# Value spreading by transfers from the third group on, with new instruction orders, in a fused patch, attention and expert kernel

## The diff under test

For groups 2 to 7 the four masked multiplications are replaced by four transfers from `vt` to `vs`, issued by SyncE at written places among the weight loads. Each moves 32 partitions, 512 pieces of 64 bytes in all. Each parity of the group has a semaphore of its own, and TensorE's `context` and VectorE's `values` wait for it. Groups 0 and 1 keep the multiplications, both now on ScalarE. The orders of all five engines are written anew: patches and attention steps stand in other places, and splits of weights move between ScalarE, VectorE and POOL. The amount of work for TensorE is the same.

```diff
+SPREAD_FROM = 2
 SP_ORDER = """
-w.0-5 x.4 w.6-7 x.5 w.8 x.6 w.9 x.7 w.10-11 b2 w.12-47
+w.0-4 x.4 w.5 x.5 w.6-7 x.6 w.8-9 x.7 w.10-11 b2 w.12-20 v.2-3 w.21-25 v.4-5 w.26-33 v.6-7 w.34-47
 PE_ORDER = """
-patch.0.0-5 setup patch.1.0-1 setupv patch.1.2-5 hnt.0 patch.2.0-1 proj.0 patch.2.2 hnt.1 patch.2.3-4 proj.1
-patch.2.5 patch.3.0 keys.0 patch.3.1-5 scores.0 patch.4.0 keys.1 patch.4.1-5 probs.0 patch.5.0 hnt.2 patch.5.1-3
...
+patch.0.0-5 setup patch.1.0-1 setupv hnt.0 patch.1.2-4 proj.0 patch.1.5 patch.2.0-5 patch.3.0-1 hnt.1 patch.3.2-3
+proj.1 patch.3.4 keys.0 hnt.2 patch.3.5 patch.4.0-2 scores.0 patch.4.3-5 keys.1 patch.5.0-4 probs.0 patch.5.5
+scores.1 hnt.3 patch.6.0 context.0 patch.6.1-3 probs.1 patch.6.4-5 patch.7.0 context.1 proj.2 x2t.0 patch.7.1-5
+x2t.1 proj.3 up.0.0-1 keys.2 up.0.2-3 scores.2 up.0.4-5 keys.3 up.0.6-7 down.0.0 up.1.0 scores.3 down.0.1 up.1.1
+probs.2 down.0.2 probs.3 up.1.2 context.2 hnt.4 context.3 down.0.3 up.1.3 down.0.4 up.1.4 down.0.5 up.1.5 x2t.2
...
 ACT_ORDER = """
-hi.0.0-2 hnt.0 squares.0 hnt.1 root.0 squares.1 hi.0.3 hi.1.0 root.1 queries.0 values.1 hi.1.1-2 exp.0 queries.1
...
+hnt.0 hi.0.0 squares.0 hi.0.1 values.0 hi.0.2 root.0 hnt.1 hi.0.3 hi.1.0-1 squares.1 hi.1.2 queries.0 root.1 hi.1.3
...
 DVE_ORDER = """
-position resid.0 stats.0 norm.0 setupv setupw resid.1 stats.1 norm.1 values.0 sums.0 normqk.0 values.1 sums.1
...
+position resid.0 stats.0 setupv norm.0 setupw values.0 resid.1 stats.1 sums.0 lo.0.1 norm.1 resid.2 stats.2 normqk.0
...
 POOL_ORDER = """
-power.0 lo.0.0-2 power.1 values.0 lo.0.3 lo.1.0-1 power.2 lo.1.2 power.3-4 lo.1.3 power2.0-1 values.2-3 lo.3.0-3
...
+power.0 lo.0.0 power.1 lo.0.2 power.2 lo.0.3 lo.1.0-3 lo.2.0 power.3-4 lo.2.2 hi.3.0 power2.0 lo.3.0 hi.3.3 power2.1
...
+        v_spread = [sem(f"v_spread{i}") for i in range(2)]
...
+        def wait_values(eng, g):
+            if g < SPREAD_FROM:
+                eng.wait_ge(v_ready, g + 1)
+            else:
+                eng.wait_ge(v_spread[g % 2], 64 * ((g - SPREAD_FROM) // 2 + 1))
...
+            def spread_values(g):
+                sp.wait_ge(vt_ready, g + 1)
+                sp.wait_ge(ctx_done, g - 1)
+                for n in range(4):
+                    rows = slice(32 * n, 32 * (n + 1))
+                    sp.dma_start(vs[rows, g % 2, :, :, :, n, 0:HD].rearrange("p c j h d -> p (c j h) d"),
+                                 vt[rows, g % 2, :, :].rearrange("p c (x d) -> p (c x) d", d=HD)).then_inc(v_spread[g % 2], 16)
...
             def context(g):
                 pe.wait_ge(pt_ready, g + 1)
-                pe.wait_ge(v_ready, g + 1)
+                wait_values(pe, g)
...
             def values(g):
                 dve.wait_ge(proj_done, g + 1)
                 if g >= 2:
-                    dve.wait_ge(v_ready, g - 1)
+                    wait_values(dve, g - 2)
```

More of the change, by code:

```diff
@@ L54 @@
 SP_ORDER = """
-w.0-5 x.4 w.6-7 x.5 w.8 x.6 w.9 x.7 w.10-11 b2 w.12-47
+w.0-4 x.4 w.5 x.5 w.6-7 x.6 w.8-9 x.7 w.10-11 b2 w.12-20 v.2-3 w.21-25 v.4-5 w.26-33 v.6-7 w.34-47
 """
 PE_ORDER = """
-patch.0.0-5 setup patch.1.0-1 setupv patch.1.2-5 hnt.0 patch.2.0-1 proj.0 patch.2.2 hnt.1 patch.2.3-4 proj.1
-patch.2.5 patch.3.0 keys.0 patch.3.1-5 scores.0 patch.4.0 keys.1 patch.4.1-5 probs.0 patch.5.0 hnt.2 patch.5.1-3
-hnt.3 scores.1 context.0 patch.5.4-5 probs.1 patch.6.0-3 context.1 x2t.0 patch.6.4-5 patch.7.0-4 proj.2 x2t.1
@@ new lines @@
+scores.1 hnt.3 patch.6.0 context.0 patch.6.1-3 probs.1 patch.6.4-5 patch.7.0 context.1 proj.2 x2t.0 patch.7.1-5
+x2t.1 proj.3 up.0.0-1 keys.2 up.0.2-3 scores.2 up.0.4-5 keys.3 up.0.6-7 down.0.0 up.1.0 scores.3 down.0.1 up.1.1
+probs.2 down.0.2 probs.3 up.1.2 context.2 hnt.4 context.3 down.0.3 up.1.3 down.0.4 up.1.4 down.0.5 up.1.5 x2t.2
+down.0.6 x2t.3 up.1.6 down.0.7 up.1.7 down.1.0 up.2.0 down.1.1 up.2.1 down.1.2 up.2.2 down.1.3 up.2.3 hnt.5 down.1.4
+up.2.4 down.1.5 up.2.5 down.1.6 up.2.6 down.1.7 up.2.7 down.2.0 up.3.0 down.2.1 proj.4 up.3.1 down.2.2 proj.5 up.3.2
@@ new lines @@
+down.2.3 up.3.3 down.2.4 keys.4 up.3.4 down.2.5 up.3.5 keys.5 hnt.6 scores.4 down.2.6 scores.5 up.3.6 down.2.7
+up.3.7 probs.4 down.3.0 probs.5 up.4.0 context.4-5 down.3.1 hnt.7 up.4.1 down.3.2 up.4.2 x2t.4 down.3.3 up.4.3
+down.3.4 up.4.4 x2t.5 down.3.5 proj.6 up.4.5 proj.7 down.3.6 up.4.6 down.3.7 up.4.7 keys.6 down.4.0 up.5.0 keys.7
+scores.6 down.4.1 up.5.1 down.4.2 probs.6 up.5.2 scores.7 context.6 down.4.3 probs.7 up.5.3 context.7 down.4.4 x2t.6
+up.5.4 down.4.5 x2t.7 up.5.5 down.4.6 up.5.6 down.4.7 up.5.7 down.5.0 up.6.0 down.5.1 up.6.1 down.5.2 up.6.2
@@ L75 @@
+down.5.3 up.6.3 down.5.4 up.6.4 down.5.5 up.6.5 down.5.6 up.6.6 down.5.7 up.6.7 down.6.0 up.7.0 down.6.1 up.7.1
+down.6.2 up.7.2 down.6.3 up.7.3 down.6.4 up.7.4 down.6.5 up.7.5 down.6.6 up.7.6 down.6.7 up.7.7 down.7.0 up.8.0
+down.7.1 up.8.1 down.7.2 up.8.2 down.7.3 up.8.3 down.7.4 up.8.4 down.7.5 up.8.5 down.7.6 up.8.6 down.7.7 up.8.7
+down.8.0 up.9.0 down.8.1 up.9.1 down.8.2 up.9.2 down.8.3 up.9.3 down.8.4 up.9.4 down.8.5 up.9.5 down.8.6 up.9.6
+down.8.7 up.9.7 down.9.0-7
 """
 ACT_ORDER = """
-hi.0.0-2 hnt.0 squares.0 hnt.1 root.0 squares.1 hi.0.3 hi.1.0 root.1 queries.0 values.1 hi.1.1-2 exp.0 queries.1
@@ new lines @@
+hi.2.0 hnt.2 values.1 exp.0 queries.1 hi.2.1 probs.0 hi.2.2-3 hnt.3 exp.1 probs.1 hi.3.1-2 squares.2 x2t.0 root.2
+x2t.1 squares.3 hidden.0.0-1 queries.2 root.3 hidden.0.2-5 queries.3 hidden.0.6-7 exp.2 hidden.1.0 exp.3 probs.2
+sigmoid.0 probs.3 hidden.1.1-2 hnt.4 hidden.1.3-5 x2t.2-3 hidden.1.6-7 hidden.2.0-3 hnt.5 sigmoid.1 hidden.2.4-6
+hi.4.0-2 hidden.2.7 hidden.3.0 squares.4 hidden.3.1 root.4 squares.5 hidden.3.2-3 root.5 queries.4 hidden.3.4-5
+queries.5 hnt.6 exp.4 hidden.3.6 exp.5 probs.4-5 hidden.3.7 hi.6.0-1 hidden.4.0 hnt.7 hi.6.2 hidden.4.1-2 x2t.4
@@ L87 @@
+hidden.4.3 x2t.5 hidden.4.4 squares.6 hidden.4.5 root.6 squares.7 hidden.4.6 hi.7.0 root.7 hidden.4.7 queries.6
+keys.6 hidden.5.0 queries.7 hi.7.1 exp.6 hidden.5.1 hi.7.3 probs.6 hidden.5.2 exp.7 probs.7 hidden.5.3 x2t.6
+hidden.5.4 sigmoid.2 x2t.7 hidden.5.5-7 hidden.6.0-7 hi.8.0-1 hidden.7.0 hi.8.3 hidden.7.1-6 hi.9.0 hidden.7.7
+hi.10.0-1 hidden.8.0-1 hi.10.2-3 hidden.8.2-6 hi.11.0-1 hidden.8.7 hidden.9.0-7
 """
 DVE_ORDER = """
-position resid.0 stats.0 norm.0 setupv setupw resid.1 stats.1 norm.1 values.0 sums.0 normqk.0 values.1 sums.1
@@ L90 @@
[L90 to L99, removed]
@@ L100 @@
-low.6.2 bias.1.1 low.6.3 bias.1.2 low.6.4 bias.1.3 low.6.5-6 mix.5 lo.8.0 low.6.7 lo.8.1-3 low.7.0-6 mix.6 low.7.7
-low.8.0-6 mix.7 lo.11.0-1 low.8.7 lo.11.2-3 low.9.0-6 mix.8 low.9.7 mix.9
+position resid.0 stats.0 setupv norm.0 setupw values.0 resid.1 stats.1 sums.0 lo.0.1 norm.1 resid.2 stats.2 normqk.0
+norm.2 values.1 sums.1 keys.0 normqk.1 resid.3 softmax.0 resid.4 stats.3 keys.1 stats.4 norm.3 resid.5 lo.2.1
+softmax.1 context.0 lo.2.3 resid.6 x2.0 context.1 sums.2 lo.3.1 x2.1 resid.7 x2t.0 values.2 x2t.1 normqk.2 sums.3
@@ new lines @@
+low.0.0 values.3 keys.2 low.0.1 normqk.3 low.0.2-3 softmax.2 low.0.4-5 keys.3 low.0.6 lo.3.3 low.0.7 logits.0
+softmax.3 logits.1 low.1.0 route.0 norm.4 conditions.0 weights.0 context.2-3 x2.2 low.1.1 x2.3 low.1.2-4 stats.5
+x2t.2-3 mix.0 norm.5 low.1.5-7 stats.6 low.2.0 stats.7 low.2.1 logits.2-3 route.1 low.2.2 conditions.1 low.2.3
+norm.6 weights.1 norm.7 low.2.4-5 mix.1 low.2.6 lo.4.0-3 low.2.7 values.4 low.3.0 sums.4 low.3.1 values.5 normqk.4
+sums.5 low.3.2-3 normqk.5 keys.4 low.3.4 keys.5 softmax.4 low.3.5 softmax.5 mix.2 low.3.6 lo.5.0-1 low.3.7 context.4
@@ new lines @@
+lo.5.3 logits.4 x2.4 context.5 lo.6.2 x2t.4 x2.5 logits.5 low.4.0-3 x2t.5 values.6 low.4.4 sums.6 low.4.5 values.7
+normqk.6 sums.7 mix.3 low.4.6 normqk.7 low.4.7 keys.7 softmax.6 low.5.0-1 softmax.7 low.5.2 context.6 logits.6 x2.6
+context.7 x2t.6 low.5.3 x2.7 logits.7 route.2 low.5.4 conditions.2 weights.2 x2t.7 low.5.5-6 mix.4 bias.0.0-3
+bias.1.0 low.5.7 low.6.0 bias.1.1-3 low.6.1-6 mix.5 low.6.7 low.7.0 lo.8.2-3 low.7.1-6 mix.6 low.7.7 lo.9.1 low.8.0
+lo.9.3 lo.10.0 low.8.1 lo.10.2-3 low.8.2-6 mix.7 lo.11.0 low.8.7 low.9.0-6 mix.8 low.9.7 mix.9
@@ L102 @@
 """
 POOL_ORDER = """
-power.0 lo.0.0-2 power.1 values.0 lo.0.3 lo.1.0-1 power.2 lo.1.2 power.3-4 lo.1.3 power2.0-1 values.2-3 lo.3.0-3
-power.5-7 power2.2-3 values.5 lo.4.0-2 power2.4 lo.4.3 power2.5 hi.5.0-3 hi.6.0-2 values.6-7 hi.6.3 hi.7.0-3
-power2.6-7 hi.8.0-3 lo.9.0-3 hi.10.0 lo.10.0 hi.10.1 lo.10.1 hi.10.2 lo.10.2 hi.10.3 lo.10.3
+power.0 lo.0.0 power.1 lo.0.2 power.2 lo.0.3 lo.1.0-3 lo.2.0 power.3-4 lo.2.2 hi.3.0 power2.0 lo.3.0 hi.3.3 power2.1
+lo.3.2 power2.2-3 power.5-7 hi.4.3 hi.5.0-3 lo.5.2 power2.4 lo.6.0-1 hi.6.3 power2.5 lo.6.3 lo.7.0-1 hi.7.2 lo.7.2-3
@@ L107 @@
+power2.6-7 lo.8.0-1 hi.8.2 hi.9.1-3 lo.9.0 lo.9.2 lo.10.1 hi.11.2-3 lo.11.1-3
 """
@@ L349, in _ @@
                     load_w(*at)
+                elif kind == "v":
+                    spread_values(*at)
                 elif kind == "b2":
```

## What the kernel has to compute

```python
p = patches(x)                                  # 64 images x 16 tokens, 768 features
h = p @ W.T + b + pos_emb                       # 1024 tokens x 256
n = layernorm(h)                                # per image, 16 heads of 16, T = 16, causal
q_c = rms_norm(heads(n) @ W_DQ.T @ W_UQ.T);  k_c, v = split(heads(n) @ W_DKV.T @ W_UKV.T)
attn = softmax([q_c, q_c @ W_QR.T] . [rms_norm(k_c), heads(n) @ W_KR.T] * scale + causal)
h = h + (attn @ v) @ W_O.T
m = layernorm(h)
u = sigmoid(m @ Wu + bu);  k = clip(ceil(4 * u), 1, 4)
y[e] = relu(m @ W1[e] + b1[e]) @ W2[e] + b2[e]  # 4 experts, 256 -> 1024 -> 256
out = h + sum_i where(k >= i, u / i, 0) * y[(token + i - 1) % 4]
```

## Where the time went without the edit

| what | before |
|---|---|
| median of 3 runs | 254.39 us |
| the profiled execution's own time | 254.25 us |
| its span | 252.2 us |
| TensorE matmul busy | 245.6 us (97%) |
| TensorE weight load busy | 221.5 us (88%) |
| VectorE busy | 163.6 us (65%) |
| ScalarE busy | 150.0 us (59%) |
| POOL busy | 85.4 us (34%) |
| spreading of values on POOL (line 699) | 24 instructions, mean 1005 ns |
| spreading of values on ScalarE (line 591) | 8 instructions, median 506 ns |
| granted TensorE clock | 1.00 |

### Its profile

The page is one execution under the profiler, slowest core; times in us unless marked ns, Lnnn a source line. Parts: engine busy times, 40 slices in busy tenths (PEclk is TensorE's granted clock), DMA queues, the critical chain, the costliest instruction groups (busy, mean ns, idle before and its releaser), DMA issues.

```text
span 252.2 us, 5282 instructions
## 1 busy us (share of the span) xinstructions
PE 245.6 (97%) x2056; PEld 221.5 (88%) x2056; DVE 163.6 (65%) x386; ACT 150.0 (59%) x298; POOL 85.4 (34%) x92
## 2 busy tenths in 40 slices
PE   8979998999999999999999999999999999999995
PEld 7768886999999999888888999889998999899995
DVE  0559799998886558998738779959234422922521
ACT  2447986896688986678693555444547454745400
POOL 3288625774141507686402000005004990000000
DMA  7993722132000131261500000003200450000011
GB/s 243 378 321 132 270 62 69 44 127 86 0 3 3 47 82 44 85 206 40 166 7 0 4 0 1 3 0 96 73 0 26 144 166 0 3 0 0 3 43 42
DMA packets 13464, 19.02 MB, mean 75 GB/s; under 512 B 1136, under 2 KB 8960, under 8 KB 13440
## 3 DMA queue, kind: packets, MB, share of 16 engines
q1 hardware_dynamic: 13440, 18.69, 22.7%
HBM read 17.64 MB, written 1.05 MB: 74 GB/s over the span
## 4 chain that ended last, share of the span: by engine, by line
PE 88%; DVE 3%; DMA 2%; SPq 2%; POOL 2%; ACT 1%; issue 1%; POOLq 0%; DVEq 0%; ACTq 0%
PE psum L366 84%; DMA raw<-w 2%; POOL w1l L719 2%; ACT w1h L625 1%; PE psum L406 1%; PE psum L454 1%; PE psum L428 1%; PE psum L432 1%; PE psum L472 1%; SPq L314 1%; SPq L336 0%; DVE nk L787 0%; DVE w1l L898 0%; SPq L343 0%; DVE x2t_l L859 0%
## 5 line engine op out<-in xcount | busy, mean ns | idle before, releaser
L637 ACT ACTIVATE hid_h<-psum,keep_sb 128x512 fp32r<-128x512 f32 (+1 forms) x80 | 48.5, 606 | 64.2 <-PE psum L366 59.2
L903 DVE TENSOR_TENSOR hid_l<-hid,hid_h 128x512 fp32r<-128x512 f32 (+1 forms) x80 | 49.9, 636 | 51.1 <-ACT hid L638 50.9
L366 PE MATMUL psum<-w2h,hid_h 128*128 128x256 f32 x256 | 73.3, 286 | 0.0
L366 PE MATMUL psum<-w2h,hid_l 128*128 128x256 f32 x256 | 72.4, 283 | 0.0
L366 PE MATMUL psum<-w2l,hid_h 128*128 128x256 f32 x256 | 72.4, 283 | 0.0
L366 PE MATMUL psum<-x2t_h,w1h 128*128 128x512 f32 (+1 forms) x160 | 57.3, 358 | 1.2 <-DVE x2t_l L859 1.2
L366 PE MATMUL psum<-x2t_l,w1h 128*128 128x512 f32 (+1 forms) x160 | 56.0, 350 | 0.0
L366 PE MATMUL psum<-x2t_h,w1l 128*128 128x512 f32 (+1 forms) x160 | 55.5, 347 | 0.0
L366 PEld LDWEIGHTS psum<-w2h,hid_h 128*128 128x128 f32 x256 | 48.9, 191 | 2.4
L366 PEld LDWEIGHTS psum<-w2l,hid_h 128*128 128x128 f32 x256 | 48.9, 191 | 1.7
L366 PEld LDWEIGHTS psum<-w2h,hid_l 128*128 128x128 f32 x256 | 48.9, 191 | 0.0
(11 more groups left out here) (95 smaller groups left out, 306.3 us busy)
## 6 DMA issues: line engine op xcount, KB each, us to landing
raw<-w SPq DMA_DIRECT2D x48, 256.0 KB, 2.9
xt<-x_t SPq DMA_DIRECT2D x6, 384.0 KB, 4.4
head_sb<-head_t SPq DMA_DIRECT2D x3, 384.0 KB, 3.6
out<-acc SPq DMA_DIRECT2D x8, 128.0 KB, 2.1
b_sb<-b_rows SPq DMA_DIRECT2D x1, 512.0 KB, 4.6
head_sb<-x_t SPq DMA_DIRECT2D x1, 384.0 KB, 7.4
hid<-first SPq DMA_DIRECT2D x1, 256.0 KB, 4.7
keep_sb<-keep SPq DMA_DIRECT2D x1, 170.5 KB, 5.0
```

The lines of the kernel that those rows point to most:

```text
L366: return pe.matmul(o, a, b, start=first, stop=last, skip_group_check=not group)
L637: act.activation(hid_h[:, fc, 0:width], ps, ACT.Relu, bias=b1)
L903: dve.tensor_tensor(hid_l[:, fc, 0:width], hid[:, k % HR, 0:width], hid_h[:, fc, 0:width].bitcast(F32), ALU.subtract).then_inc(hidl_ready, 1)
```

## Timing with the edit

The edit hardly moved the run time (-0.22%).

The changed kernel took 253.99 us (median of 20 runs, 253.18 to 254.32), the kernel before beside it 254.45 us (20 runs). The ratio is 0.9978, with a 95% interval of 0.9969 to 0.9987: faster by about 0.5 us, a third of the 1.5 us forecast. The profiled execution took 253.60 us, its span is 251.8 us.

What follows compares the result with a forecast made beforehand. TensorE was taken to bound the kernel, busy 245.6 of 252.2 us. Most of its 1.5 and 1.2 us early waits would go, likeliest 1.5 us: 254.4 - 1.5 = 252.9 us, 8 times in 10 between 251.3 and 256.3 us.

Steps and rivals of the forecast that it cites:

- the 1.5 us forecast: Before 42.5 us: most of TensorE's two waits go, gaining 0.5 to 2.7 us, likeliest 1.5 us.
- the two early waits of TensorE: Before 42.5 us: 1.5 us at line 406 and 1.2 us at the first expert step, most of both expected to go.
- TensorE bounds, and freeing POOL and ScalarE brings nothing by itself: Expert stage: POOL and ScalarE are not waited for, so taking about 24 us and 4 us off them gains nothing.
- The 4 us off ScalarE: Spreading work that the change was said to take off ScalarE, 4 us, bringing nothing by itself.
- The 1.5 us wait for group 1's rows: Line 406: three POOL low parts, about 1.3 us each, preceded group 1's power; the new list puts only one ahead.
- The 1.2 us wait of the first expert step: First expert step, waiting for `x2t_l`: the new orders thin VectorE's long queue, so most of 1.2 us goes.
- After 42.5 us nothing changes: From 42.3 us to the last accumulation at 249.6 us TensorE shows no wait; gains lie only before 42.5 us.
- A spread of 2048 packets takes 8.7 us at 68 ns each: One group's transfer: 128 packets per engine at about 68 ns take 8.7 us, against about 4 us on POOL.
- The way to a slower kernel: TensorE stands before `context.3` and `context.5` some 2 us each, plus one more early stall; slower by over 0.2%: 0.30.
- The 256.5 us: Whole-kernel time forecast, about, if slow 64-byte packets stall TensorE before two contexts and the early order adds one stall.

## Review

### Why the prediction was right or wrong

The main cause of the outcome: the new orders took away the two early waits of TensorE (1.5 and 1.2 us), but they also put POOL's weight splits (the low parts) at the moments at which VectorE normalises, and each holds it for up to 1 us. TensorE then waits for VectorE in new places, 0.8 us at 41.2 and 0.6 us at 109.6 us. The later place is the dear one. With POOL's low parts kept back there alone, the kernel took 252.96 us instead of 253.99 (ratio to the kernel before 0.9946 instead of 0.9978), and TensorE's same matmuls ran 1.1 us earlier from there on. With a low part kept back at the earlier place too it took 252.56 us (0.9926), a gain of 1.8 us over the kernel before; with the same matmuls compared in both traces, the earlier place gave 0.2 us of it.

- **TensorE bounds, and freeing POOL and ScalarE brings nothing by itself.** Right. With the new orders and the spreading back on POOL (85.2 us busy instead of 61.1) the ratio was 0.9970, against 0.9978 with the transfers, with overlapping intervals. The 4 us off ScalarE were a misreading: it makes eight of these multiplications before and after, for groups 1 and 4 and then for groups 0 and 1.
- **The 1.5 us wait for group 1's rows goes when its power passes POOL's low parts.** Right in the change. It is not worth its length alone: in the old orders with only this swap the wait fell to 0.6 us and the ratio was 0.9992, not distinct from 1.
- **The 1.2 us wait of the first expert step mostly goes, as the new orders thin VectorE's queue.** This step failed. The queue did not thin: VectorE was busy for 28.4 us of the first 40 us, against 25.9 us before (sums of its 10 us windows). It took over low parts of weights and one group's keys, and four of its instructions between 19 and 38 us ran 0.8 to 0.95 us longer, each under a low part on POOL, against one such before; that alone is as much as the difference. The wait moved one step up TensorE's list, to the transpose ahead of the expert layers, and kept 0.8 us. TensorE had been 1.8 us ahead at 18.4 us and was 0.8 us ahead at the first expert step, instead of the forecast 1.5. With one POOL low part kept back at 36.2 us the normalising there took 0.41 us instead of 1.35 and the ratio was 0.9957, but most of the wait came back as two others and TensorE itself gained 0.2 us. What took the rest of the 1.8 us no run shows; three of the four long instructions lie there, between 19.9 and 26.8 us.
- **After 42.5 us nothing changes.** This step failed too, and here a run shows what took the time. The forecast took the gap-free middle of the kernel before for a property of TensorE's work, but the orders there were made anew too. TensorE was 0.8 us ahead, like for like, at the first expert step and 0.45 us ahead from the sixth unit on; a new wait of 0.6 us at 109.6 us lies between. With the POOL low parts kept back there, three stretched instructions fell from between 1.25 and 1.37 us to about 0.41, TensorE gained 1.1 us and the ratio went to 0.9946.
- **A spread of 2048 packets takes 8.7 us at 68 ns each.** Far too much. Queue 1 grew by 12672 packets and from 22.7% to 26.2% of 16 engines' time, which makes, as an estimate, about 11 ns a packet (0.262 x 251.8 x 16 us less 0.227 x 252.2 x 16 us, over 12672), and the 24 transfers landed 2.1 us after their issue in the median, 3.3 us at most. The 68 ns were those of loads with packets of 1.4 KB on average, 22 times as long. The Trainium skill, page "DMA: Bandwidth & Descriptors", section "Why small descriptors are slow (HBM only)", says that transfers from SBUF to SBUF do not suffer the penalty of small pieces. This trace does not bear that out by the byte: 64 bytes in about 11 ns are 6 bytes a ns, where the loads' 1.4 KB in 68 ns are 20.
- **The way to a slower kernel is TensorE standing before a context.** It did not happen in the change. It did when the transfers were put into the old orders behind a weight load that had to wait: TensorE waited 5.8 us for them and the kernel took 263.61 us. The mechanism there was SyncE's list, in order, not the packets. The 256.5 us given for this way are also less than its own terms: two stalls of 2 us and a further one on 252.9 us come to over 256.9 us.

How POOL holds VectorE is seen in which lines grew: normalising from SBUF (466 to 647 ns on average) and the products and sums of two SBUF tiles (475 to 635 and 425 to 606 ns), while the same size read from PSUM stayed at 424 ns. The Trainium skill, page "SBUF — State Buffer", section "Who interferes with whom", states that "a DVE instruction with two SBUF inputs contends with a GpSimd instruction that reads SBUF", that `tensor_scalar` can too, and that the one that issues second is blocked until the first is done. The traces agree: the long instructions ahead of the wait at 109.6 us began 0.1 to 0.3 us after a POOL low part of 1.28 us and ended 0.1 to 0.3 us behind it.

What stays open is which of the many moves in the new orders carries the 0.8 us at the first expert step, and how much of the gain from keeping POOL's low parts back is due to a low part of VectorE's own (0.7 us) that was moved with them. At the later place the chain of waits speaks for POOL: the three stretched instructions on it fell by 2.8 us together, while that low part's share of the chain was that it held POOL's power for 0.95 us instead of 0.55. No run keeps the two apart.

### What to carry to other kernels

When lists of several engines are made anew, the waits that a profile shows are not a sum to be collected: ask which engine feeds the next wait and whether its own work before it grew. On a chain through VectorE, look at what POOL does at the same moment. Here a POOL subtraction of 1.28 us, placed in POOL's list right behind the power that releases VectorE, started just ahead of a normalising of 0.41 us and made it take 1.35 to 1.37 us; a semaphore that held POOL back for a few microseconds brought about 1 us, and taking 24 us of work off POOL brought nothing. When a wait is gone, compare the same matmul in both traces before counting the gain: at the earlier place a wait of 0.8 us went and TensorE gained 0.2 us. Price a transfer by rows of its own kind and place it in the issuing engine's list behind nothing that waits longer than its data.

### What the runs showed of the hardware that was not expected

- A VectorE instruction of 0.41 us took 1.35 us under a POOL subtraction of 1.28 us. POOL is held in turn: its power on 128x1 took 0.55 us alone and 0.95 us at 35.31 us, where a low part on VectorE had begun at 35.16 us.
- Transfers of 32 KB in pieces of 64 bytes, issued four in a row, landed in 2.1 us in the median, no later than stores of 128 KB (2.2 us).
- In the kernel whose transfers stood badly, TensorE stood nearly idle from 58 to 62 us (0.51 us busy) and its granted clock over the next 4 us was 0.57, most of it at the lower of its two levels, 1.2 GHz (0.50 from 63 to 65 us), then 1.00 again. The same followed the second wait, of 2.3 us (0.57 from 100 to 104 us). So a wait there cost more than its length: the kernel took 263.61 us against 254.30, 9.3 us more, with 5.8 us of waits for transfers. The windows (columns: the length, busy us of each engine with the count, the clock, DMA share and GB/s):

```profile
58.00:62.00 4.00, 0.51 (x33) 0.54 (x32) 0.67 (x3) 0.49 (x2) 1.45 (x3) 1.00 0.58 94
62.00:66.00 4.00, 4.00 (x32) 3.90 (x22) 3.35 (x11) 1.84 (x5) 0.72 (x1) 0.57 0.46 88
66.00:70.00 4.00, 4.00 (x61) 3.77 (x61) 1.95 (x7) 2.07 (x5) 0.00 (x1) 1.00 0.02 4
```
